# First attention of a two-layer tower: maxima 20 tasks ahead of the scores, and a value projection interleaved with the first maxima

**Profiler page.** One profiled execution on the slowest core, in us unless ns is written; L12 is line 12 of the kernel. 1 busy time (PEld: TensorE's weight loads), 2 busy tenths in 40 slices (PEclk: granted clock), 3 DMA queues, 4 the chain that ended last, 5 costly groups with the idle time before them and its releaser, 6 DMA issues.

```text
span 1232.7 us, 27773 instructions
## 1 busy us (share of the span) xinstructions
PE 1038.4 (84%) x11110; PEld 492.2 (40%) x11110; DVE 1027.8 (83%) x3008; ACT 547.0 (44%) x754; POOL 236.3 (19%) x175
## 2 busy tenths in 40 slices
PE   6898888888887887449987887745899999999998
PEld 3331111111111111333212331323677777777777
DVE  5767888778887883688989988789999999999972
ACT  5516666566665667311034566412343333343331
POOL 7100400000000000200036326000133233233342
PEclk7758999889998898866559988855899999999999
DMA  2311011210000000333000000000000000000000
GB/s 71 45 25 24 12 27 28 34 20 1 2 1 1 1 1 2 137 51 52 0 2 1 2 2 1 2 1 3 2 3 7 6 3 8 5 5 7 5 5 9
DMA packets 15105, 18.95 MB, mean 15 GB/s; under 512 B 7209, under 2 KB 9725, under 8 KB 14720
## 3 DMA queue, kind: packets, MB, share of 16 engines
q1 hardware_dynamic: 14368, 16.12, 7.1%
q0 software_dynamic: 608, 1.06, 0.3%
HBM read 6.37 MB, written 1.05 MB: 6 GB/s over the span
## 4 chain that ended last, share of the span: by engine, by line
DVE 49%; PE 30%; SPq 9%; issue 5%; DMA 3%; ACT 2%; POOL 1%; DVEq 0%; ACTq 0%; POOLq 0%
DVE mhalf L1319 12%; SPq L443 8%; DVE mhalf L1439 5%; PE ps L900 4%; DVE probs L1589 4%; DVE vall L1702 4%; PE ps L1164 3%; DVE splits L1705 3%; PE ps L1153 3%; PE ps L870 3%; DVE probs L1581 2%; PE ps L1141 2%; PE ps L1113 2%; DMA big<-sh 2%; PE ps L890 2%
## 5 line engine op out<-in xcount | busy, mean ns | idle before, releaser
L1319 DVE TENSOR_REDUCE mhalf<-ps 128x1 f32<-128x512 f32 x512 | 316.5, 680 | 76.3 <-PE ps L870 76.2
L667 ACT ACTIVATE probs<-ps 128x1024 f32<-128x1024 f32 x256 | 249.7, 1022 | 136.1 <-PE ps L890 136.1
L870 PE MATMUL ps<-big 48*128 48x512 bf16 x512 | 192.0, 435 | 58.2 <-DMA big<-sh 38.5
L589 POOL TENSOR_TENSOR probs<-dist,big 128x512 f32<-128x512 f32 x92 | 118.1, 1301 | 335.7 <-DVE splits L1705 266.8
L890 PE MATMUL ps<-big 51*128 51x512 bf16 x512 | 154.8, 422 | 6.3 <-DMA big<-sh 4.6
L900 PE MATMUL ps<-probs,big 128*32 128x512 f32 x1024 | 151.3, 666 | 0.4 <-ACT probs L667 0.4
L870 PEld LDWEIGHTS ps<-big 48*128 48x128 bf16 x512 | 41.8, 97 | 273.4 <-DVE mhalf L1319 184.6
L749 ACT ACTIVATE big<-ps 128x512 f32<-128x512 f32 x128 | 69.5, 595 | 175.6 <-PE ps L1141 164.7
L1153 PE MATMUL ps<-xT,big 128*128 128x256 f32 x512 | 138.4, 394 | 1.0 <-DVE probs L1718 1.0
L1164 PE MATMUL ps<-probs,big 128*128 128x256 f32 x512 | 131.8, 381 | 3.4 <-ACT probs L767 3.4
L1141 PE MATMUL ps<-splits,vall 64*128 64x32 bf16 x6144 | 88.2, 175 | 26.7 <-DVE splits L1705 24.4
(11 more groups left out here) (219 smaller groups left out, 1304.7 us busy)
## 6 DMA issues: line engine op xcount, KB each, us to landing
big<-splits SPq DMA_DIRECT2D x64, 48.0 KB
big<-sh SPq DMA_DIRECT2D x192, 1.0 KB
big<-splits SPq DMA_DIRECT2D x80, 32.0 KB, 2.2
big<-L_ffn_w_down_in SPq DMA_DIRECT2D x1, 2048.0 KB, 7.9
big<-L_ffn_w_up_in SPq DMA_DIRECT2D x1, 2048.0 KB, 12.4
big<-splits SPq DMA_DIRECT2D x16, 96.0 KB, 2.8
big<-splits SPq DMA_DIRECT2D x64, 16.0 KB
big<-splits SPq DMA_DIRECT2D x16, 64.0 KB, 2.3
```

The costliest lines, as they stand in the source:

```text
L589: pool.tensor_tensor(gated[:, q % 2], relued[:, q % 2], ge[:, m % 2, 2 * q:2 * q + 2, :], ALU.mult)\
L667: act.activation(probs[:, V % 2, 2 * pr:2 * pr + 2, :], score_ps[:, E % 2], ACT.Exp, scale=D0 ** -0.5).then_inc(exp_done, 1)
L870: pe.matmul(ring_slot(ring_no["max", k]), QS[HEADS_AT[par], n, qh, x, qt * P:(qt + 1) * P], KS[HEADS_AT[par], n, x, kh * QC:(kh + 1) * QC] ...
L1319: dve.tensor_reduce(mhalf0[:, u % 2, 8 * par + 4 * x + qt, kh:kh + 1], ring_wait(ring_no["max", k]), X, ALU.max)\
```

**Old kernel.**

- time, median of 3 runs: 1239.31 us (1235.39 to 1242.09)
- profiled execution, its own time: 1234.67 us
- its span: 1232.7 us
- mean granted TensorE clock: 0.862
- busy TensorE (PE) / VectorE (DVE) / ScalarE (ACT) / GpSimd (POOL): 1038.4 / 1027.8 / 547.0 / 236.3 us
- scores of the first attention begin: 88.15 us into the span
- scores of its last half unit begin: 475.99 us into the span

**Computes.**

```python
h = take(W.T, x)                                   # x: (2, 1024) tokens, 128 features
h = h + attn0(layernorm(h));  h = h + ffn0(layernorm(h))
h = h + attn1(layernorm(h));  h = h + ffn1(layernorm(h))

def attn0(inputs, wq, bq, wk, bk, wv, bv, gamma, beta):   # 16 heads of 8
    q = relu(inputs @ wq + bq)
    k = relu(inputs @ wk + bk)
    v = relu(inputs @ wv + bv)
    scores = einsum("bqhd,bkhd->bhqk", q, k) / sqrt(8)
    attn = softmax(scores, axis=-1)
    out = einsum("bhqk,bkhd->bqhd", attn, v).reshape(b, s, h) + inputs
    return batchnorm(out) * gamma + beta               # over batch and sequence
...
```

**Modification.** The lead of the max tasks grows from 12 to 20, so 52 tasks instead of 44 run before the first half unit, and the transposed maxima of the next half unit are taken at step 6 instead of 10. The value projection of sequence 1 stood behind those first tasks, alternating between banks 0 and 1 with a wait for ScalarE at each tile. Its eight tiles are now issued one after every third max task, packed four to a bank in banks 0 and 1, which the scores use later. ScalarE takes them once all four of a bank are done.

```diff
--- before.py
+++ after.py
@@ -42,7 +42,7 @@
 STACKED = ((0, 3, slice(0, 1), slice(0, 3)), (3, 2, slice(1, 3), slice(0, 1)), (5, 1, slice(1, 2), slice(1, 2)))
 ROWS = sum(group[1] for group in STACKED)
 LEAD1 = 12
-LEAD0 = 12
+LEAD0 = 20
 HALVES = 2 * UNITS
 HMAX = 32
 MAXES = HMAX * HALVES
@@ -330,7 +330,7 @@
             g = HMAX * (u + 1) + LEAD0 + 2 * e
             return [k for k in (g, g + 1) if k < MAXES]
 
-        O_TURN, MAX_TURN = 3, 10
+        O_TURN, MAX_TURN = 3, 6
         ring_no = {}
         for k in range(HMAX + LEAD0):
             ring_no["max", k] = len(ring_no)
@@ -349,6 +349,10 @@
         def ring_bank(r):
 
             return ps[:, 4 + r % 3, :]
+
+        def v_bank(t):
+
+            return ps[:, 6 + t % 2, 0:C] if t < KT else ps[:, t // 4 - 2, t % 4 * P:t % 4 * P + P]
 
         def max_bank(n, i):
 
@@ -614,9 +618,9 @@
             def take_v(b):
 
                 for kt in range(KT):
-                    act.wait_ge(v_done, KT * b + kt + 1)
+                    act.wait_ge(v_done, KT * b + (kt // 4 * 4 + 4 if b else kt + 1))
                     act.activation(vst0[:, 4 * b:4 * b + 4, kt, :, 0:D0],
-                                   ps[:, (0 if b else 6) + kt % 2, 0:C].rearrange("p (g h d) -> p g h d", g=4, h=HL),
+                                   v_bank(KT * b + kt).rearrange("p (g h d) -> p g h d", g=4, h=HL),
                                    ACT.Relu).then_inc(v_out, 1)
 
             act.wait_ge(w_in, 16 * 8)
@@ -837,20 +841,20 @@
                         pe.matmul(ps[:, 2 + 2 * i + j, :], wts[:, i, :], xT[:, at:at + QC], start=True, stop=True)\
                             .then_inc(proj, 1)
 
-            def project_v(b):
-
-                for t in range(KT * b, KT * b + KT):
-                    if t >= 2:
-                        pe.wait_ge(v_out, t - 1)
-                    o = ps[:, (0 if b else 6) + t % 2, 0:C]
-                    pe.matmul(o, xT[:, t * P:(t + 1) * P], wts[:, 2, :], start=True, stop=False)
-                    pe.matmul(o, ones[0:1, :], rows[0:1, 0, :], start=False, stop=True).then_inc(v_done, 1)
+            def project_v(t):
+
+                if 2 <= t < KT:
+                    pe.wait_ge(v_out, t - 1)
+                o = v_bank(t)
+                pe.matmul(o, xT[:, t * P:(t + 1) * P], wts[:, 2, :], start=True, stop=False)
+                pe.matmul(o, ones[0:1, :], rows[0:1, 0, :], start=False, stop=True).then_inc(v_done, 1)
 
             turn_ln(1)
             pe.wait_ge(w_in, 16 * 8)
             pe.wait_ge(fold_out, 8)
             project(0)
-            project_v(0)
+            for t in range(KT):
+                project_v(t)
             turn_ln(2)
             project(1)
 
@@ -926,9 +930,10 @@
             pe.wait_ge(v_out, KT)
             for k in range(HMAX + LEAD0):
                 max_task(k)
+                if k % 3 == 2 and k < 3 * KT:
+                    project_v(KT + k // 3)
                 if k == HMAX + 1:
                     turn_max(0)
-            project_v(1)
             pe.wait_ge(v_out, NT)
             for u in range(HALVES):
                 half_unit(u)
```

**Forecast.** The prediction took late-landing shift rows, not any engine's work, to bound each half unit. From 1239.3 us it took 61 for the half units, added 12 for SyncE's queue and took 3 for the front: 1187 us, range 1175 to 1207.

**After the run.** The kernel now needs 4.1% less time.

| | before | after |
|---|---|---|
| time, median | 1240.69 us (4 runs, 1235.39 to 1242.09) | 1189.89 us (4 runs, 1184.65 to 1191.15) |
| ratio | | 0.959 (95% interval 0.9548 to 0.9632) |
| span of the profiled execution | 1232.7 us | 1182.9 us |

What follows compares the result with a forecast made beforehand.

Steps and rivals of the forecast that it cites:

- the front: Start to first scores: serial value projection of 12.0 us goes, eight maxima cost 4.8 us, VectorE waits about 4; net 3 gained.
- the term for the queue: SyncE issues a stack load behind the shift, 24.5 us together; six half units held 2.5 us each, about 12 us given back.
- The wait: Before each half unit's scores: twelve shift-row DMAs must issue and land, idling TensorE 2.74 us and VectorE 2.81 us.
- The size per half unit: Each change of half unit: 2.8 us pause plus 1.3 us lost afterwards, 4.1 us removed; 61 us over 15 changes.
- The 1.3 us of the forecast: After each pause: granted clock 0.77, 11 VectorE instructions in 7.41 us against 15 in 7.66 us; about 1.3 us lost.
- about 22 us: Half unit after the change: VectorE's pace, 32 maxima in 19.9 us plus shift, normalising and handoffs.
- The 1.6 us that the forecast named for the landing: Shift rows before a half unit: 1.6 us to land, named after twelve DMA issues of 7.36 us on SyncE's queue.
- 3 us of slack: Half units with a shift and a stack load: some 3 us of slack set against the queue's hold.
- 4 us was put: First 24 maxima: projection matmuls, 1.44 us a tile at half clock, compete with them; VectorE should wait about 4 us.
- all 15 changes of half unit: Across the first attention: the same 4.1 us taken away at each of 15 changes, 61 us in all.
- The way to be slower: Denser matmul stream keeps the restart clock throughout: 29.6 us a half unit, 1293 us in all; slower had chance 0.02.

**Why the prediction of 1187 us held.**

The prediction said that each half unit waits for its shift rows and not for an engine, that the longer lead removes this wait, that the queue of SyncE then becomes the limit where it also issues stack loads, and that the front gains a little. The measured time is 1189.9 us. The steps happened as described; the term for the queue was 5 us too small, and other terms made up for half of that.

**The wait was the cause, and it is shown.** Before the change TensorE stood 2.74 us before a half unit until the last of twelve shift-row DMAs had landed; the changed kernel has no such wait in half units 8 to 13. With the lead of 20 alone the kernel took 0.9634 of the time before, with the interleaved projection alone 0.9976. With the old lead of 12 and four shift DMAs instead of twelve (2.46 us of issue instead of 7.4 us) it took 0.9502: the wait disappeared without any change of lead (that kernel leaves out two of the three parts of the shift). The main cause of the 51 us is that the shift rows, issued four steps earlier, land before TensorE wants them.

**The size per half unit: 4.1 us was forecast.** It was worked out as 2.8 us of pause and 1.3 us of restart at a lower clock. Undisturbed half units went from 156.10 / 6 = 26.0 us to 130.80 / 6 = 21.8 us, 4.2 us. TensorE's waits for shift rows in the 156.10 us before the change (us in total, times, longest us):

```profile
PE ps L870 <- DMA big<-sh: 16.4, 6, 2.7
```

So the pauses are 16.4 / 6 = 2.7 us each. The other 1.5 us are what is left; they go with the restart, and the granted clock of the stretch rose from 0.92 to 1.00. The 1.3 us of the forecast do not follow from the counts it gave: the 7.41 us after a pause held 11 VectorE instructions, where 7.66 us at full clock held 15. At the full pace 11 take 5.6 us, so 1.8 us are lost by that count, and 1.2 us by the matmuls (40 instead of 49). The steady pace is VectorE's: 127.80 us busy of 130.80 us. The "about 22 us" of the forecast was right. The 1.6 us that the forecast named for the landing count from the start of the last row's issue, not from the end of the twelve: in the half unit read there the queue was through at 345.94 us, and TensorE went on at 347.01 us.

**What SyncE's queue gives back: 12 us was forecast, 17.5 us measured.** The queue of the changed kernel from the first shift on (start us, us of issue):

```profile
75.04 7.81 SPq L447 DMA_DIRECT2D big<-sh  x12
82.89 17.14 SPq L410 DMA_DIRECT2D big<-splits  x24
100.08 7.39 SPq L447 DMA_DIRECT2D big<-sh  x12
107.52 17.14 SPq L410 DMA_DIRECT2D big<-splits  x24
124.70 28.65 SPq L447 DMA_DIRECT2D big<-sh  x24
...
245.74 181.17 SPq L447 DMA_DIRECT2D big<-sh  x108
```

Between the rows from 75.04 to 124.70 us the queue is never free: a shift of 7.4 us and a load of 17.14 us follow each other every 24.6 us, more than the 21.75 us that a half unit wants. (The last two rows hold the shifts of several half units, with the time between them.) Half units 1 to 7 took 169.78 us, 7 x 21.75 = 152.2 us would have been their own pace, so 17.5 us were lost. TensorE's waits for shift rows from 111 to 281 us, and the starts of half units 1, 5 and 7:

```profile
PE ps L874 <- DMA big<-sh: 11.5, 5, 3.6
```

```profile
108.57 0.39 PE L874 MATMUL ps<-big 48*128 48x512 bf16 x1 [0.31 <-DMA big<-sh]
...
204.96 0.61 PE L874 MATMUL ps<-big 48*128 48x512 bf16 x1 [3.65 <-DMA big<-sh]
...
254.22 0.39 PE L874 MATMUL ps<-big 48*128 48x512 bf16 x1 [2.82 <-DMA big<-sh]
```

These waits are 11.5 us in sum, and that this is close to the 12 us of the forecast is chance, since they are not the whole loss. From the start of half unit 1 to that of half unit 7 pass 254.22 - 108.57 = 145.65 us, the same time as between the first issues of their shifts, 245.74 - 100.08 = 145.66 us, and 15.2 us more than six half units at 21.75 us. In five of the six the queue is never free between one shift and the next, so it sets the time, and the slow restart behind a wait does not come on top: it takes part of the time for which TensorE would otherwise have waited. (The sixth has no load and took 21.3 us.) The remaining 2.4 us fall into half unit 7, where no load follows and the restart behind the wait counts. The 7.40 us that follow two of the waits have a granted clock of 0.63 and 0.54 and hold 9 and 8 VectorE instructions.

```profile
204.96:212.36 7.40, 7.40 (x38) 1.95 (x40) 5.06 (x9) 4.47 (x5) 0.00 (x0) 0.63 0.36 51
254.22:261.62 7.40, 7.40 (x33) 1.39 (x33) 4.97 (x8) 4.47 (x5) 0.00 (x0) 0.54 0.00 0
```

The forecast had put 2.5 us for each of six pairs of a shift and a load, less 3 us of slack. That is the term that was mis-sized: in the trace a half unit with such a pair takes 24.6 to 25.5 us of the queue against 21.75 us, so 2.9 to 3.7 us each, and a steady half unit has 2.2 us to spare (its first shift row is sent 10.6 us ahead of its start, and 8.4 us are needed). With four shift DMAs instead of twelve in the changed kernel these half units took 152.2 us, and the loss was gone.

**The front: 3 us was forecast, 3.45 us measured.** The serial projection of 12.0 us goes and eight maxima of 0.6 us come. Between them VectorE waits for the projection's matmuls, here for one tile:

```profile
60.45 1.89 DVE L1324 TENSOR_REDUCE mhalf<-ps 128x1 f32<-128x512 f32 x3 [0.52 <-PE ps L874]
60.77 0.79 PE L849 MATMUL ps<-wts,xT 128*128 128x128 f32 x2
...
61.49 0.79 PE L850 MATMUL ps<-rows,ones 1*128 1x128 f32 x2
...
84.74 1.00 PE L894 MATMUL ps<-big 51*128 51x512 bf16 x2
```

It idles 0.52 us for most groups of three maxima, since TensorE spends 0.72 us on each of the two matmuls of a tile at the lower clock; over the 24 maxima that is 0.71 + 5 x 0.52 = 3.3 us, where 4 us was put. The first scores start at 84.70 us instead of 88.15 us. Little of what the interleaving gives here reaches the end: with the lead of 20 alone the scores began 8.0 us later than in the full change, but the last output copy of the attention came only 1.5 us later. In the full change SyncE's queue holds half unit 1 to 25.9 us, where it took 22.5 us with the lead alone.

**Other terms made up for part of the queue.** The forecast took the same 4.1 us for all 15 changes of half unit. Half unit 14, which now also holds 12 maxima instead of 20, gained 5.7 us, and half unit 15 only 1.0 us; half unit 0 gained 2.9 us. That the forecast came within 3 us is in part luck: 5.5 us too little on the queue, some 3 us too little in these gains and the front. The sum of the parts is 49.8 us in the profiled executions, where the forecast had 61 - 12 + 3 = 52 us.

**The way to be slower** that was named, the clock of the restarts (0.77 in the stretch read) throughout, did not come: in half units 8 to 13 the denser stream had a granted clock of 1.00. The Trainium skill says in "TensorE: Matmul & The Clock Gate", Part 1, that the throttled state is the default and that activity releases it; by that rule a denser stream is throttled less and not more, and this trace agrees, with 0.92 before and 1.00 after in half units 8 to 13.

**What to carry to other kernels.**

When an engine pauses regularly for small DMAs, add up the whole path behind it (reduction, split, issues in one queue, landing), and compare it with the distance in time between its producer and its consumer; a longer lead, or fewer issues, removes the pause, and either does as long as the rows arrive first. Then ask what the queue is asked for in the new, shorter period: here 24.6 us of issue in a period of 21.8 us became the next limit. The Trainium skill advises in "DMA: Bandwidth & Descriptors", "Rules for kernel authors", to coalesce many small transfers; the runs agree for the number of issues, since four issues in place of twelve made both kernels faster (ratios 0.9502 and 0.9448 to the kernel before), although those kernels got there by leaving out two parts of the shift, and not by merging transfers.

**What the runs showed of the hardware.**

- DMA issues of SyncE cost the queue's time by their number: twelve rows of 1 KB took 7.4 us, four took 2.46 us, some 0.62 us each, and the 24 DMAs of a stack load, of 16 KB and more each, took 17.14 us, 0.71 us each.
- A pause can cost more than its length: one of 3.65 us on TensorE was followed by 7.40 us at a granted clock of 0.63. Before the change each half unit lost 1.5 us beside its pause of 2.7 us; where the queue of SyncE set the pace, the starts of the half units followed its rows, and the slow restart cost nothing more. Without waits for shift rows the mean granted clock was 1.00 over 130 us.
- Not tried was the stack loads on another engine's queue, so it stays open whether they would cost nothing there.
